# Routing the tokens of an expert layer chunk by chunk inside the attention before it, and scattering the experts' results into the output

### What does this kernel compute?

```python
# _layernorm(h): (h - mean) / sqrt(var + 1e-5)
h = h + _L3_attn_ref(_layernorm(h), L3_attn_W_attn, ...)     # causal attention, 16 heads of 16
h = h + _L3_ffn_ref(_layernorm(h), L3_ffn_Wr, L3_ffn_br, L3_ffn_W1, L3_ffn_W2)

def _L3_ffn_ref(hidden_states, Wr, br, W1, W2):              # H, FFN, E = 256, 1024, 8
    x = hidden_states.reshape(-1, h)
    route = jax.nn.sigmoid(x @ Wr + br)
    max_prob = jnp.max(route, axis=1, keepdims=True)
    max_ind = jnp.argmax(route, axis=1)
    out = jnp.zeros_like(x)
    for e in range(n_experts):
        mask = (max_ind == e)[:, None].astype(x.dtype)
        y = jax.nn.gelu(x @ W1[e], approximate=False) @ W2[e]
        out = out + mask * y
    return (out * max_prob).reshape(b, s, h)
```

### What was edited?

Routing runs by chunk inside `attn3`: chunk c is routed in steps 8+4c to 12+4c of the pipeline, the last two chunks in part behind it. Each expert has a fixed region of 12 blocks of 128 rows in `sorted_x`, and a row now holds the token's `h`, mean, rstd, gate and number. Of the 19 tiles the first eight are the first block of each expert, the other eleven are read from a table. The gate is made of Exp, an addition and a reciprocal in place of Sigmoid. Tiles are normalised after loading, and each result, multiplied and added to `h`, is scattered straight into the output by token number. Two ring buffers are loaded from the start of `attn3`, two at its end. `sorted_x` is now cleared in 108 blocks of 128 x 260 in place of 19 of 128 x 256.

```diff
+REGION = (NTOK + TILE - 1) // TILE
+LATER = NTILE - E3
+ROW = D + 4
+def routed_at(k):
+    def chunk_from(first):
+        c, g = divmod(k - first, G)
+        return c if g == 0 and 0 <= c < NCHUNK - 1 else None
+    return tuple(chunk_from(2 * G + n) for n in range(5))
...
+        blocks = E3 * REGION + LATER + 1
...
-            for k in range(NTILE):
+            for k in range(blocks):
                 load(sp, "zero", sorted_x[k * TILE:(k + 1) * TILE, :], zrow[:])
...
+            def load_weights(n):
+                if n >= RING:
+                    sp.wait_ge(y_ready, n - RING + 1)
...
+            def load_rows(n):
+                if n >= RING:
+                    sp.wait_ge(y_sent[n % RING], 16 * (n // RING))
...
+            sp.wait_ge(rstd_ready.sem, rstd_ready.before("attn3"))
+            load_weights(0)
+            load_weights(1)
+            sp.wait_ge(rstd_ready.sem, rstd_ready.before("expert"))
+            load_weights(2)
+            load_weights(3)
+            for n in range(2):
+                sp.wait_ge(rows_sent[n], 8 * NGROUP)
+            for n in range(RING):
+                load_rows(n)
+            for n in range(RING, NTILE):
+                if n == E3:
+                    sp.wait_ge(table_ready, 1)
+                load_weights(n)
+                load_rows(n)
...
+            def send_rows(c):                                   # GpSimd
...
+                pool.wait_ge(rows_staged, c + 1)
+                pool.wait_ge(placed, c + 1)
+                for g in range(G):
+                    pool.indirect_dma_start(
+                        out=sorted_x, out_offset=bass.IndirectOffsetOnAxis(
+                            ap=place_of[:, G * c + g:G * c + g + 1], axis=0),
+                        in_=staged[c % 2][:, g, :], in_offset=None).then_inc(rows_sent[c % 2], 16)
...
+            for n in range(NTILE):
+                pool.wait_ge(y_ready, n + 1)
+                pool.indirect_dma_start(
+                    out=out, out_offset=bass.IndirectOffsetOnAxis(ap=e_token[:, n % RING:n % RING + 1], axis=0),
+                    in_=ye[:, n % RING, :], in_offset=None, bounds_check=NTOK - 1, oob_is_err=False
+                ).then_inc(y_sent[n % RING], 16)
...
+            def rows_T(c):                                      # TensorE
+                pe.wait_ge(rows_normed, c + 1)
+                pb = slots.take(pe, ("rT", c))
+                for g in range(G):
+                    for kb in range(KB):
+                        last = transpose_group(pb, xhat[:, c % 2, g, :], g, kb)
+            def route_logits(c):
...
+                done(rows_by_w(pb, r_xT, w_route, E3), ("l", c))
+            def expert_ranks(c):
+                pe.wait_ge(chosen, c + 1)
...
+                    if layer == 3:
+                        turned, logits, _, picked, _ = routed_at(k)
+                        if turned is not None:
+                            rows_T(turned)
+                        if logits is not None:
+                            route_logits(logits)
+                        if picked is not None:
+                            expert_ranks(picked)
+                last = NCHUNK - 1
+                if layer == 3:
+                    outputs_T(last)
+                    projected(last)
+                    expert_ranks(last - 1)
+                    rows_T(last)
+                    route_logits(last)
+                    expert_ranks(last)
...
+            def stage_rows(c):                                  # ScalarE
...
+                sc.copy(to[:, :, 0:D], h[:, at, :])
+                sc.copy(to[:, :, D], mean[:, at])
+                sc.copy(to[:, :, D + 1], rstd[:, at])
+                sc.copy(to[:, :, D + 3], rank8[...]).then_inc(rows_staged, 1)
+            def exponentials_of_logits(c):
+                sc.activation(r_e, r_log[c % 2], ACT.Exp, scale=-1.0).then_inc(route_exp, 1)
...
+            def experts_of(c):                                  # VectorE
...
+                chain(v.tensor_scalar(r_p, r_e, 1.0, None, ALU.add))
+                chain(v.reciprocal(r_p, r_p))
+                chain(v.tensor_reduce(p, r_p, AX_X, ALU.max))
+                chain(v.tensor_tensor(r_eq, r_p, bc(p, T, G, E3), ALU.is_equal))
+                chain(v.tensor_tensor(r_sc, r_eq, rk3, ALU.mult))
+                chain(v.tensor_reduce(r_m2, r_sc, AX_X, ALU.max))
+                v.tensor_tensor(r_oh[c % 2], rk3, bc(r_m2, T, G, E3), ALU.is_equal).then_inc(chosen, 1)
+            def places(c):
+                for g in range(G):
+                    n = G * c + g
+                    chain(v.tensor_tensor(r_base[:, n + 1, :], r_base[:, n, :], r_in[:, 1, ...], ALU.add))
+                chain(v.tensor_tensor(r_at, r_in[:, 0, :]..., r_base[:, G * c:G * c + G, :], ALU.add))
+                chain(v.tensor_tensor(r_at, r_at, r_oh[c % 2], ALU.mult))
+                chain(v.tensor_reduce(r_pos, r_at, AX_X, ALU.add))
+                v.tensor_copy(place_of[:, G * c:G * c + G], r_pos).then_inc(placed, 1)
...
+                    experts_of(last - 1)
+                    add_to_h(last, ("y", last), True)
+                    counts_in(last - 1)
+                    places(last - 1)
+                    norm_rows(last)
+                    logits_in(last)
+                    experts_of(last)
+                    counts_in(last)
+                    places(last)
...
+            def tile_rows(n):
+                u = n % RING
+                v.wait_ge(rows_in[u], 16 * (n // RING + 1))
+                v.tensor_copy(e_token[:, u:u + 1], xe[:, u, D + 3:D + 4])
+                v.tensor_scalar(e_xn[:, n % 2, :], xe[:, u, 0:D], xe[:, u, D:D + 1], xe[:, u, D + 1:D + 2],
+                                ALU.subtract, ALU.mult).then_inc(tile_normed, 1)
...
+                for n in range(NTILE):
+                    u = n % RING
+                    if n + 1 < NTILE:
+                        tile_T(n + 1)
+                    if n + 2 < NTILE:
+                        tile_rows(n + 2)
+                    if n >= RING:
+                        v.wait_ge(y_sent[n % RING], 16 * (n // RING))
+                    pb = slots.filled(v, ("y", n))
+                    v.scalar_tensor_tensor(ye[:, u, :], pb[:, 0, 0:D], xe[:, u, D + 2:D + 3], xe[:, u, 0:D],
+                                           ALU.mult, ALU.add).then_inc(y_ready, 1)
-            for _ in loop(v, "out"):
-                for g in range(NGROUP):
-                    v.wait_ge(y_back[g], 16)
-                    v.scalar_tensor_tensor(h[:, g, :], rows[:, g, :], max_p[:, g:g + 1], h[:, g, :],
-                                           ALU.mult, ALU.add).then_inc(final.up(), 1)
```

More of the change, by code:

```diff
@@ L71 @@
 STAGES = ["init", "tok", "attn0", "mix", "ffn0", "attn1", "ffn1", "wquant", "attn2", "ffn2", "attn3",
-          "route", "place", "first", "expert", "last", "out"]
-BODIES = {s: NTILE // RING if s == "expert" else 1 for s in STAGES}
+          "expert"]
+BODIES = {s: 1 for s in STAGES}
 def steps():
@@ L122, in attn @@
                 yield ("xT", x)
+            if routed:
+                turned, logits, _, chosen, _ = routed_at(k)
+                if turned is not None:
+                    yield ("rT", turned)
+                if logits is not None:
+                    yield ("l", logits)
+                if chosen is not None:
+                    yield ("pre", chosen)
         last = NCHUNK - 1
-        yield from (("y", last - 1), ("oT", last), ("y", last))
+        if routed:
+            yield from (("oT", last), ("y", last), ("pre", last - 1), ("rT", last), ("l", last), ("pre", last))
+        else:
+            yield from (("y", last - 1), ("oT", last), ("y", last))
     def attn2():
@@ L181, in unit_lists @@
         "ffn2": list(ffn2()),
[L182 to L189, removed]
+        "attn3": list(attn(2, routed=True)),
+        "expert": [("xT", 0)] + [x for n in range(NTILE) for x in (("h", n, 0), ("h", n, 1), ("xT", n + 1), ("y", n))
+                                 if x != ("xT", NTILE)],
     }
@@ L353, in tower @@
         small = sb("small", [T, 3, T])
[L354 to L355 removed]
+        rank8 = sb("rank8", [T, E1 + E3 + NGROUP])
+        tile_no = sb("tile_no", [1, LATER, E3])
         xtok = sb("xtok", [P, NCHUNK * T + 2 * D])
@@ L487, in tower @@
         om_set = sem("one_minus_set")
[L488 to L498, removed]
+        rows_normed = sem("rows_normed")
+        rows_staged = sem("rows_staged")
+        route_exp = sem("route_exp")
+        chosen = sem("chosen")
+        placed = sem("placed")
+        rows_sent = [sem(f"rows_sent{n}") for n in range(2)]
+        table_ready = sem("table_ready")
+        w_in = [sem(f"w_in{k}") for k in range(RING)]
+        rows_in = [sem(f"rows_in{k}") for k in range(RING)]
+        tile_normed = sem("tile_normed")
+        y_ready = sem("y_ready")
+        y_sent = [sem(f"y_sent{k}") for k in range(RING)]
         f0_x = view(act, 0, 2, 2, KB, CH)
@@ L548, in tower @@
```

(219 more changed lines are left out.)

186 lines of the change are left out of this document (88 added, 98 removed).

### What did one profiled run look like?

The page is one execution under the profiler, slowest core; times in us unless marked ns, Lnnn a source line. Parts: engine busy times, 40 slices in busy tenths (PEclk is TensorE's granted clock), DMA queues, the critical chain, the costliest instruction groups (busy, mean ns, idle before and its releaser), DMA issues.

```text
span 1268.0 us, 22188 instructions
## 1 busy us (share of the span) xinstructions
PE 1096.1 (86%) x9310; PEld 875.4 (69%) x9310; DVE 713.8 (56%) x1414; ACT 417.3 (33%) x678; POOL 209.8 (17%) x186
## 2 busy tenths in 40 slices
PE   6899989898999999999999997997899940999980
PEld 4788866676565597887868776775677740888870
DVE  6778767778666533354453599886788650011002
ACT  3566642773222332230403311111666510111110
POOL 1101122113211100000000124443101016000006
PEclk7899999899999999999999999998899955999995
DMA  8100041000000000000000010000000004977723
GB/s 283 42 2 2 2 163 43 1 1 2 1 1 1 1 1 2 1 2 1 2 1 1 2 42 1 1 1 1 2 2 2 2 1 140 367 289 293 293 83 96
DMA packets 19580, 68.70 MB, mean 54 GB/s; under 512 B 5221, under 2 KB 12006, under 8 KB 13858
## 3 DMA queue, kind: packets, MB, share of 16 engines
q1 hardware_dynamic: 14994, 61.86, 13.1%
q0 software_dynamic: 4496, 5.54, 1.4%
HBM read 59.36 MB, written 8.00 MB: 53 GB/s over the span
## 4 chain that ended last, share of the span: by engine, by line
PE 60%; DVE 24%; ACT 6%; issue 4%; POOL 4%; DMA 2%; SPq 0%; DVEq 0%; POOLq 0%; ACTq 0%
PE ps L849 11%; PE ps L1294 6%; PE ps L1386 6%; PE ps L1393 6%; PE ps L839 4%; PE ps L1279 4%; PE ps L1129 3%; PE ps L1243 2%; PE ps L1256 2%; DVE work L1927 2%; PE ps L933 2%; PE ps L1266 2%; DVE work L1926 2%; PE ps L887 2%; DVE stats L1799 2%
## 5 line engine op out<-in xcount | busy, mean ns | idle before, releaser
L700 POOL TENSOR_TENSOR var_eps<-moments,c_eps 92x4 f32<-92x4 f32 x31 | 8.0, 259 | 673.9 <-DVE mean L1806 673.8
L1294 PE MATMUL ps<-work,w2a 128*128 128x368 f32 x256 | 80.3, 473 | 3.6 <-issue 3.6
L1747 ACT ACTIVATE work<-ps 128x512 f32<-128x512 f32 x38 | 22.7, 597 | 164.0 <-PE ps L1386 164.0
L1294 PEld LDWEIGHTS ps<-work,w2a 128*128 128x128 f32 x256 | 48.3, 190 | 33.6 <-issue 4.2
L1334 PE MATMUL ps<-wf,work 128*92 128x256 f32 x192 | 51.4, 413 | 10.5 <-DVE h L2295 9.7
L2390 DVE COPY work<-ps 128x256 f32<-128x256 f32 x19 | 8.1, 425 | 91.8 <-PE ps L1377 91.8
L1484 ACT ACTIVATE work<-work 92x736 f32<-92x736 f32 x64 | 52.5, 820 | 20.8 <-DVE work L1927 20.5
L933 PE MATMUL ps<-ident,work 92*92 92x92 f32 x512 | 50.5, 251 | 8.0 <-ACT work L1484 7.1
L933 PEld LDWEIGHTS ps<-ident,work 92*92 92x92 f32 x512 | 43.3, 128 | 17.4 <-ACT work L1484 9.8
L1513 ACT COPY work<-ps 92x736 f32<-92x736 f32 x64 | 46.7, 771 | 23.5 <-PE ps L933 22.8
L1815 DVE TENSOR_TENSOR h<-h,ps 92x1024 f32<-92x1024 f32 x20 | 24.3, 1215 | 51.5 <-PE ps L1306 24.2
(11 more groups left out here) (324 smaller groups left out, 2651.2 us busy)
## 6 DMA issues: line engine op xcount, KB each, us to landing
w2a<-in_W SPq DMA_DIRECT2D x20, 1024.0 KB, 6.9
w<-in_W SPq DMA_DIRECT2D x10, 1024.0 KB, 7.2
wf<-in_W SPq DMA_DIRECT2D x8, 1024.0 KB, 7.4
w2a<-in_w2a SPq DMA_DIRECT2D x1, 4096.0 KB, 12.5
w2a<-in_w SPq DMA_DIRECT2D x2, 1280.0 KB, 5.1
sorted_x<-zrow SPq DMA_DIRECT2D x19, 128.0 KB, 2.2
work<-sorted_x SPq DMA_DIRECT2D x19, 128.0 KB, 7.2
sorted_y<-work POOLq DMA_DIRECT2D x19, 128.0 KB, 5.2
```

Source lines behind the costliest of these rows:

```text
L1294: last = pe.matmul(pb[:, m, 0:CH], wt[:, j, m * P:(m + 1) * P], a2_uv[:, b, j, :], start=(b == 0 and j == 0), stop=(b == 1 and j == 7))
```

### What were the times without the change?

| what | value |
|---|---|
| time, median of 3 runs | 1268.48 us (1268.34 to 1268.94) |
| time of the profiled execution | 1270.01 us |
| span in its trace | 1268.0 us |
| busy: TensorE / VectorE / ScalarE / GpSimd | 86% / 56% / 33% / 17% |
| end of the last projection of attn3 to the expert stage's first transposes | 1014.4 to 1075.2 us |
| first transposes to the last result of a tile | 1075.2 to 1233.2 us |
| last result of a tile to the end of the span | 1233.2 to 1268.0 us |

### What did the forecast say?

Three serial stretches were taken to bound the kernel: routing and scatters behind attn3, 19 tiles on a busy TensorE, and the tail. Sum: 1268.5 - 34 + 12 - 29 = 1217.5, say 1217 us, range 1207 to 1231.

### Did it help?

The kernel now needs 3.6% less time.

The changed kernel takes 1222.05 us (median of 4 runs, 1219.25 to 1226.13) against 1268.41 us of the kernel before in the same comparison: 0.964 of its time, 95% interval 0.9605 to 0.9675. The profiled execution took 1224.43 us, its span is 1222.4 us.

A forecast was written before the change was run, and what follows sets the result against it.

The forecast's parts named there:

- About 27 us for 60.8: From attn3's last projection to the first tile's transposes: only the last chunk's share stays, about 27 us for 60.8, gain 34.
- The estimate of 16 us for one chunk's routing: Behind attn3's last projection: routing one chunk takes 16 us, half of the 32.5 us for all chunks.
- Charge 12 us: Inside attn3: routing three chunks there costs 12 us in all, from 3 us TensorE and 5 us VectorE per chunk.
- About 6 us for 34.8: Behind the last tile's result: one scatter, about 6 us, replaces the 34.8 us tail, gain 29.
- Tiles keep their pace: In the 19 tiles: number and TensorE work stay the same, so the pace was expected to hold.
- Clearing 108 blocks of sorted_x has no price: Near the kernel's start: the longer clearing runs far from sorted_x's first use; no time was charged in the sum.
- The strongest way to the other side: In the 19 tiles: row loads wait for scatters and weights, 3 us more each, end about 1274 us; chance of slower 0.04.
- 34 us less the 12 charged: Ahead of the tiles: gain of 34 us behind attn3, less 12 us for three chunks' routing moved into it.

### Why the prediction held, and which step of it was off

The forecast was 1217 us, 1207 to 1231; measured were 1222.05 against 1268.41 us. The main cause of the gain is GpSimd's indirect transfers leaving the serial path. Two parts carry it. Behind the last tile, one scatter into the output replaces store, 16 gathers, 16 additions and 16 writes: the stretch falls from 34.8 to 6.4 us, and with the old end put back alone the kernel took 1253.58 us. Ahead of the tiles, the scatters of a chunk run under the routing of the next: with all routing behind the attention, scattering each chunk as soon as it was ready took 1222.48 us and holding all scatters until the last chunk was routed took 1241.4.

Point by point:

- "About 27 us for 60.8" from the last projection to the first tile's transposes: 28.7 measured. The estimate of 16 us for one chunk's routing came out at 17.6 (1031.6 to the first of its scatters at 1049.17); the four scatters took 5.6 and the way to the first transposes 5.5, for 6 and 4.6. Not only the last chunk's share is left there: the third chunk's four scatters start at 1037.94, but under the last chunk's routing.
- "Charge 12 us" for routing three chunks inside attn3: this is the step that missed. attn3's last projection ends 17.2 us later, and even that is favoured by the part ahead: the first output projection starts 3.0 us earlier, with no routing yet done, and from there to the end of the last projection the stretch is 20.2 us longer (92.4 us for 72.2). The added work itself was not underrated: about 7 us of TensorE and 9.7 of VectorE in that stretch, where 3 and 5 us for each of three chunks had been estimated. The charge left out that TensorE stands for results of VectorE (4.9 us in three waits for normalised rows) and that its granted clock falls to the lower of its two levels (0.89 over the stretch, 1.00 before): behind such a wait, of 2.12 us, 16 matmuls took 4.95 us in place of 3.69, and the last projection took 6.55 in place of 3.69.
- "About 6 us for 34.8" at the end: 6.4 measured.
- Tiles keep their pace: a later tile takes 8.0 us as before; the stretch of 19 is 2.3 us shorter, 1.5 of it in the first tile (6.5 us from its transposes to the next ones, 8.0 before).
- Clearing 108 blocks of sorted_x has no price: its transfers are issued from 18.5 to 86 us, the next load on that queue is at 174, and attn3 starts 0.8 us earlier than before.
- The strongest way to the other side, row loads queueing behind scatters and weights, did not come about: TensorE's tiles show no wait for rows behind the first.

The prediction also did not see what pays ahead of the tiles. It put that gain, 34 us less the 12 charged, down to moving three chunks' routing into attn3. With no routing inside attn3, but still chunk by chunk, the kernel took 1221.57 us: the 16.6 us that the overlap hides are paid back in an attention whose TensorE was already busy 94% (68.0 of 72.2 us). The gain is in the order of routing and scatters, and is had without touching the attention. So the sum was near for the kernel as it was built, while the credit it gave to the overlap belongs to the scatters.

How attn3's extra 20.2 us divide can only be estimated from the one trace. TensorE is busy 14.5 us more and idle 5.7 us more; about 7 of the 14.5 are net new matrix work, which leaves about 7.5 for the lower clock, 2.9 of them in the last projection. What taking away one of these would give back stays open. With the transposes of the first two chunks moved one step later, behind VectorE's normalising, the wait moved to the choice of experts (3.94 us; 1223.55 us in all). With the waits filled with transposes of the identity the stretch fell from 92.4 to 86.5 us in the trace, without a difference in time that the intervals resolve (1219.38 us).

### What carries over to other kernels?

Look first at what one engine issues in a row: 16 indirect transfers at 1.49 us are 24 us wherever they stand alone, and the cure was to issue each as soon as its part was known, or to write each tile straight to its final place while the next tile is computed. Before hiding work in a stage, look at how much room its limiting engine has; here it was 94% busy, waits and a lower clock came on top, and the hiding paid nothing. Before crediting such an overlap, try the same pieces in the same order behind the stage.

### What did the runs show of the hardware?

The same wait of TensorE does not always cost its clock. In the changed kernel the second routed chunk's transposes wait 2.12 us and then run at the lower level; timeline of the changed kernel:

```profile
987.05 1.49 PE L855 MATMUL ps<-ident,xhat 92*128 92x92 f32 x8 [2.12 <-DVE xhat L1840]
...
994.16 4.95 PE L875 MATMUL ps<-w2a,xT 128*92 128x256 f32 x16
```

In the kernel with the end put back, whose attention has the same instructions, the wait is as long and the clock stays; its timeline:

```profile
985.85 0.85 PE L870 MATMUL ps<-ident,xhat 92*128 92x92 f32 x8 [2.12 <-DVE xhat L1855]
...
990.23 3.69 PE L890 MATMUL ps<-w2a,xT 128*92 128x256 f32 x16
```

That chunk takes 33.9 us in the one and 29.9 in the other, from one output projection to the next. The Trainium skill's page "TensorE: Matmul & The Clock Gate", section "What's actually happening", states that the number of matmuls at the lower clock at a kernel's start differs between runs of the same kernel. These two traces show a difference of that kind behind a wait in the middle of a kernel: the same 8 transposes take 1.49 us in the one and 0.85 in the other. That this is why the changed kernel's runs spread over 6.9 us (1219.25 to 1226.13) is not shown: with all routing behind the attention and each chunk scattered as soon as it was ready, the runs spread over 6.5 us (1217.5 to 1223.96), and the attention's clock was 1.00 in the trace.

A scatter lands well after GpSimd is done with it: from the end of GpSimd's instruction for the last scatter ahead of the tiles (1054.8 us) to SyncE's first load of rows (1057.65) pass 2.8 us, 2.7 in the kernel before. The Trainium skill's page "DMA: Bandwidth & Descriptors", section "Anatomy of one DMA — SWDGE (gpsimd) path", gives 2.0 us plus the bytes over 436e3 for a transfer on this path; an estimate by it for 92 rows of 1040 bytes is 2.2 us. The traces, counted from the end of GpSimd's instruction to the next load, are 0.5 to 0.6 us above it. GpSimd spends less on a scatter of 128 rows into the output (0.97 us) than on one of 92 rows into sorted_x (1.18 us).
